# Expert blocks of the first 12 halves placed directly behind attention, with the rest of the layers between them

## The chip, the core and the metric

The kernel runs on one core of a Trainium2 chip. The metric is the time of one launch in microseconds, lower is better.

## The reference

The input is 8 images of 32 x 32 pixels with 128 channels. The parts that matter here, after a deformable convolution, work on 8192 tokens of 128 numbers:

```python
res = _local_rel_attention(x, ...)            # 8 heads, window of 65 tokens
xs = _layer_norm(x + res, ln1_g, ln1_b)
res = relu(xs @ W_lin + b_lin)
xs = _layer_norm(xs + res, ln2_g, ln2_b)
...
probs = softmax(xt @ Wr + br)                 # router, 8 experts
top_p, top_idx = top_k(probs, 2)
xn = (xt - mu) * rsqrt(var + eps)
xe = xn * ln_g[e] + ln_b[e]
h = gelu(xe @ W1[e] + b1[e])                  # 128 -> 512
y = h @ W2[e] + b2[e]                         # 512 -> 128
out = sum of the two chosen y, weighted
```

The kernel computes an expert only for the tokens routed to it: 2 x 8192 rows, gathered expert by expert and padded to blocks of 128 rows.

## The kernel before

The program has four stages behind each other: a front part with the convolution's offsets and samples, `middle`, `experts` and `combine`.

`middle` holds attention, the layers behind it and the routing. The tokens are cut into 16 halves of 512 (`NS`), each of 4 attention units; one beat `t` works on one of the 64 units (`NU`). Within a beat each engine has a fixed order written out by hand: PE computes the scores of unit t+1, turns out unit t-2, turns the exponentials of unit t (`turn`), does one or two matmuls of the layers of older halves (`layers`) and then `mix` of unit t-1. ACT does the exponentials, DVE the softmax and most of the routing. The layers of a half follow its attention some beats later (`V1`, `LIN`, `C2`, `V2`: variance, linear, centring, second variance). When a half is finished, PE turns it upright, ACT lifts it out of PSUM, DVE fetches its router logits and notes its statistics. Halves are routed in groups (`PARTS`): five pairs and then six single halves. A group passes `choose` (two best experts), `mark` (one-hot), `count` (a PE matmul for running counts), `place` (slot of each row) on DVE, then Pool sends each row tile with an indirect DMA to its slot in a DRAM table `slots`, 128 row tiles in all (L1359).

The beats run on to `BEATS` = NU + 14, so that the last halves' layers and routing have no attention left beside them. At the end DVE turns the totals into a table of 136 blocks (`BLOCKS`), each one of 128 rows of one expert. SP writes 8 pad tiles behind the experts' last rows (L1310); ACT multiplies `w1` by the experts' norm gain (L1779); PE folds the norm's offset into `b1`.

`experts` then walks the 136 blocks in loops of 8. In step s, SP loads block rows (L2137, 8 buffers), PE does `turn_x(s)` (L2171), `first(s-1)` (L2178) and `second(s-2)` (L2189), DVE `copy_x(s)`, `copy_w(s)`, `add_bias(s-2)` (L2243, L2250, L2256), ACT `gelus(s)` and `scale_out(s-2)` (L2221, L2214), Pool a tick and `pick(s-2)`, an indirect DMA of the block's result to `picks` (L2157, L2159). Each engine goes through its list in order; a semaphore per stage hands over. `combine` reads `picks` and adds the two rows of a token.

## Time and profile before

| what | value |
|---|---|
| median of three runs | 1398.97 us (1395.86 to 1401.28) |
| profiled execution, its own time | 1397.11 us |
| its span | 1395.3 us |
| PE busy, share of the span | 1154.0 us, 83% |
| DVE busy | 973.0 us, 70% |
| ACT busy | 756.6 us, 54% |
| POOL busy | 719.4 us, 52% |

The span is what the profiler saw of one execution; the own time of that execution is 1.8 us longer. Busy shares are means over stages with different limits, so the rows further down are taken stage by stage.

### The profile page before, as it was taken

How to read it: one execution, taken by the hardware profiler on the slowest of the kernel's cores; microseconds unless marked ns; L12 is line 12 of the kernel's file. 1: busy time of each engine (PE TensorE's matmuls, PEld its weight loads, DVE VectorE, ACT ScalarE, POOL GpSimd, SP SyncE). 2: the span in 40 equal slices, each digit the busy share in tenths (PEclk: the TensorE clock that was granted, in tenths of full speed). 3: DMA queues.
4: the chain of work that ended last, by engine and by line, in shares of the span. 5: the costliest groups of instructions: out<-in, count | busy, mean ns of one | idle time of the engine just before them, and what ended most of it. 6: DMA issues, size and time to landing. Idle time of an engine off the chain costs nothing. (4 is left out here: it accounts for less than half of the span.)

```text
span 1395.3 us, 41344 instructions
## 1 busy us (share of the span) xinstructions
PE 1154.0 (83%) x13398; PEld 775.1 (56%) x13399; DVE 973.0 (70%) x2338; ACT 756.6 (54%) x1970; POOL 719.4 (52%) x844
## 2 busy tenths in 40 slices
PE   3983498989999898899978879887672999999965
PEld 1552144444444444566656556555452999999953
DVE  4996889899898864567777777788664444444425
ACT  1221545455555533578867767676441777777740
POOL 3000287778778784012156645566663555655540
PEclk9997599999999999899999999999755999999985
DMA  3000000000000002221111212112212222222228
GB/s 132 0 0 25 25 1 1 0 0 0 0 0 0 0 1 86 64 47 30 43 46 45 52 32 69 49 48 54 97 38 57 62 67 67 67 68 66 69 85 317
DMA packets 67555, 66.63 MB, mean 48 GB/s; under 512 B 13135, under 2 KB 57167, under 8 KB 67175
## 3 DMA queue, kind: packets, MB, share of 16 engines
q1 hardware_dynamic: 56679, 43.14, 11.4%
q0 software_dynamic: 8448, 17.58, 3.9%
q10 hardware_dynamic: 2304, 4.20, 0.8%
q8 instruction: 85, 1.39, 0.4%
q14 instruction: 39, 0.32, 0.1%
HBM read 29.93 MB, written 23.00 MB: 38 GB/s over the span
## 5 line engine op out<-in xcount | busy, mean ns | idle before, releaser
L2221 ACT ACTIVATE e_hT<-e_ph,e_b 128x128 f32<-128x128 f32 x544 | 155.0, 368 | 77.3 <-PE e_ph L2178 77.3
L1652 ACT ACTIVATE a_E<-a_E,a_nm 128x96 f32<-128x96 f32 x512 | 148.8, 364 | 88.6 <-DVE a_nm L1842 87.0
L474 POOL TENSOR_TENSOR s_pc<-s_wide,VP 128x512 f32<-128x512 f32 x112 | 143.1, 1278 | 61.4 <-ACT s_wide L553 55.4
L707 PE MATMUL s_pbc<-s_AT,s_sel 120*128 120x512 bf16 x400 | 134.7, 387 | 31.7 <-ACT s_wide L553 17.0
L465 POOL TENSOR_TENSOR s_acc<-s_acc,s_pb 128x512 f32<-128x512 f32 x112 | 142.3, 1270 | 22.0 <-DVE s_pb L636 21.5
L2189 PE MATMUL e_py<-e_shared,e_hT 128*128 x1088 | 151.3, 282 | 1.4 <-ACT e_hT L2221 0.8
L718 PE MATMUL s_pout<-s_pa,s_opT 128*128 128x512 f32 x288 | 151.7, 608 | 0.0
L2178 PE MATMUL e_ph<-e_xT,e_w1s 128*128 128x128 f32 x1088 | 148.4, 280 | 0.3 <-DVE e_w1s L2250 0.2
L1359 POOL DMA_INDIRECT slots<-m_pay,m_pos x128 | 126.1, 985 | 41.7 <-issue 40.7
L2159 POOL DMA_INDIRECT picks<-e_yw,e_rows x136 | 135.0, 993 | 22.6 <-POOL e_tick L2157 21.0
L2178 PEld LDWEIGHTS e_ph<-e_xT,e_w1s 128*128 128x128 f32 x1088 | 134.5, 195 | 2.5 <-issue 1.4
L2189 PEld LDWEIGHTS e_py<-e_shared,e_hT 128*128 128x128 f32 x1088 | 132.7, 192 | 5.1 <-issue 3.3
L553 ACT ACTIVATE s_wide<-s_pbc 128x512 f32<-128x512 f32 x112 | 66.4, 593 | 115.7 <-PE s_pbc L707 115.7
L636 DVE TENSOR_TENSOR s_pb<-s_pbc,VP 128x512 f32<-128x512 f32 x144 | 98.3, 683 | 27.8 <-PE s_pbc L707 27.8
L723 PE MATMUL s_pout<-s_pc,s_opT 128*128 128x512 f32 x224 | 114.7, 593 | 0.0
L707 PEld LDWEIGHTS s_pbc<-s_AT,s_sel 120*128 120x128 bf16 x400 | 38.3, 98 | 131.2 <-issue 55.8
L636 DVE TENSOR_TENSOR s_pa<-s_pbc,VP 128x512 f32<-128x512 f32 x144 | 98.5, 684 | 12.3 <-PE s_pbc L707 11.8
L2250 DVE COPY e_w1s<-e_w 128x512 f32 x136 | 59.7, 439 | 67.9 <-issue 67.9
L2256 DVE TENSOR_TENSOR e_yb<-e_py,e_b 128x128 f32<-128x128 f32 x136 | 39.7, 292 | 76.9 <-PE e_py L2189 76.6
L1467 PE MATMUL a_ps<-e_shared,a_Q 32*32 32x96 f32 x4096 | 66.7, 255 | 21.5 <-issue 5.8
L1836 DVE SCALAR_TENSOR_TENSOR a_E<-a_ps,a_bias 128x768 f32<-128x768 f32 x64 | 61.1, 955 | 29.3 <-PE a_ps L1467 29.1
L2157 POOL TENSOR_TENSOR e_tick<-e_tick 1x1 f32<-1x1 f32 x136 | 24.9, 183 | 100.3 <-ACT e_yw L2214 100.2
(271 smaller groups left out, 2408.9 us busy)
## 6 DMA issues: line engine op xcount, KB each, us to landing
a_V<-a_VT SPq DMA_DIRECT2D x176, 68.0 KB, 2.5
e_rows<-slots SPq DMA_DIRECT2D x136, 66.0 KB, 1.8
c_y<-picks SPq DMA_DIRECT2D x16, 512.0 KB, 6.0
X<-in_x SPq DMA_DIRECT2D x8, 512.0 KB, 8.3
out<-c_o ACTq DMA_DIRECT2D x16, 256.0 KB, 5.1
picks<-e_yw,e_rows POOLq DMA_INDIRECT x136, 2.3
e_w<-in_w SPq DMA_DIRECT2D x1, 2048.0 KB, 8.0
slots<-m_pay,m_pos POOLq DMA_INDIRECT x128
```

The source lines that it names most:

```text
L465: nc.gpsimd.tensor_tensor(acc[j][:], before, prod_b[b % 3][:], ALU.add)\
L474: nc.gpsimd.tensor_tensor(prod_c[k][:].rearrange("p (a b) -> p a b", a=HALF), wide[k][:].rearrange("p (a b) -> p a b", a=HALF), window(n, ...
L636: dve.tensor_tensor(out[:].rearrange("p (a b) -> p a b", a=HALF), p_bc[bank_of["spread", t]][:].rearrange("p (a b) -> p a b", a=HALF), win ...
L707: pe.matmul(p_bc[bank_of["spread", t]][:], sel[:, t % 5, :], AT[j][:, t // 5, :], start=True, stop=True).then_inc(bc, 1)
L718: pe.matmul(p_out[j][:], opT[:], prod_a[a % 3][:], start=(a == 0), stop=False)\
L723: pe.matmul(p_out[j][:], opT[:], prod_c[(j * NC + i) % 2][:], start=False, stop=False)\
L1359: nc.gpsimd.indirect_dma_start(out=slots, out_offset=bass.IndirectOffsetOnAxis(ap=pos[:, c, a + k:a + k + 1].bitcast(U32), axis=0), in_=pa ...
L1652: act.activation(E[t % 2][:, o, :], E[t % 2][:, o, :], ACT.Exp, bias=nm[:, t % 2, o:o + 1]).then_inc(powered, 1)
L2159: nc.gpsimd.indirect_dma_start(out=picks, out_offset=bass.IndirectOffsetOnAxis(ap=rows[j][:, P:P + 1].bitcast(U32), axis=0), in_=yw[j][:], ...
L2178: last = pe.matmul(p_h[j % 2][:, q * P:(q + 1) * P], w1s[j % 2][:, q, :], xT[j % 2][:], start=True, stop=True)
L2189: last = pe.matmul(p_y[j % 2][:, 0:P], hT[j % 2][:, q, :], w2[:, bass.ds(e, 1), q * P:(q + 1) * P].rearrange("p o h -> p (o h)"), start=(q ...
L2221: ins = act.activation(hT[j % 2][:, q, :], p_h[j % 2][:, q * P:(q + 1) * P], ACT.Gelu, bias=b1[:, bass.ds(e, 1), q:q + 1].rearrange("p o h ...
```

## The change

`SPLIT` = 12 cuts the tokens into phase 0 (halves 0 to 11, at most 104 blocks) and phase 1 (halves 12 to 15, at most 40 blocks). Each phase has its own `slots`, `picks`, totals, pads and block table, so there are 144 blocks instead of 136. The beats end at 64. `experts` is gone; its stages stand in `middle` behind the beats. The first 88 steps (`UNROLLED`) are written out, and ahead of each an engine runs `between(s)`: what was left of attention, of the layers of halves 14 and 15, of the upright turning of halves 12 to 15, and the routing of the two groups (12, 13) and (14, 15). Groups (10,) and (11,) are turned earlier, and the totals and the table of phase 0 are made in beats 61 and 62 (`totals` lays the block number on partitions, PE transposes the two columns, `tables` copies them). The fold of `b1` moves into eight beats from 52 on (`FOLD`). The sends of phase 1 go one at a time between the picks of steps 20 to 82; their rows are normalised by DVE (`rows_by_vector`, two tiles per step) instead of Pool. Two square roots and two softmax exponentials go to Pool as `pow`. ACT no longer scales `w1`; `copy_w` multiplies by the gain in each block. `turn_x` waits for the last `copy_x` (one PSUM buffer `p_x`), `second` for the last `add_bias` (one `p_y`). `w2` is loaded in two parts, during the last beats. The pads of phase 1 stand on SP's queue between the loads of blocks 87 and 88. Eight more spare pads are written at the start of `middle`.

```diff
+SPLIT = 12
+PART = (SPLIT * CH, TOK - SPLIT * CH)
+REGION = tuple(n + P for n in PART)
+PBLOCKS = tuple(2 * n // P + EXPERTS for n in PART)
+BLOCKS = sum(PBLOCKS)
...
+    GA = GRP - 2
+    UNROLLED = 88
+    FOLD = {52: 0, 53: 1, 55: 2, 57: 3, 58: 4, 59: 5, 60: 6, 61: 7}
+    NTAB = 16
...
     def turn_beat(h):
-        return 7 + US * h + (8 if h <= 10 else 7 if h == 11 else 6 if h == 12 else 5)
+        return 7 + US * h + (8 if h < 10 else 7 if h == 10 else 5)
...
         last = PARTS[g][-1]
-        steps = (0, 1, 2, 3, 4) if last < 12 else (0, 1, 2, 2, 3) if last == 12 else (0, 0, 1, 1, 2)
+        steps = (0, 1, 2, 3, 4) if last < 10 else (0, 1, 2, 2, 3) if last == 10 else (1, 1, 2, 2, 3)
         return turn_beat(last) + 2 + steps[what]
...
+        w1s = [cut(at_w + j * HID, HID) for j in range(2)]
...
+        p_h, p_x, p_y = (p_s[:, 1], p_s[:, 2]), p_s[:, 3], wide(0)
...
+                def pads(ph):
+                    sp.wait_ge(final, 2 * ph + 1)
+                    for e in range(EXPERTS):
+                        row = sp.value_load(end[0:1, e:e + 1], min_val=0, max_val=SLOTS[ph] - P)
+                        sp.dma_start(slots[ph][bass.ds(row, P), :], d["c_pad"][ph, e].bitcast(F32))\
+                          .then_inc(padded, 16)
+                def complete(ph):
+                    sp.wait_ge(padded, 16 * (PADS + EXPERTS + ph * EXPERTS))
+                    sp.wait_ge(final, 2 * ph + 2)
+                    for j in range(2):
+                        sp.wait_ge(sent[j], 16 * 2 * TPC * (NS if ph else SPLIT) // 2)
+                def load(ph, b, j):
+                    row = sp.value_load(table[0:1, 0, bass.ds(b, 1)], min_val=0, max_val=SLOTS[ph] - P)
+                    sp.dma_start(block_rows[j], slots[ph][bass.ds(row, P), :]).then_inc(rows_in[j], 16)
...
+                sp.wait_ge(bias_out, 8)
+                sp.dma_start(ew.w2[:, 0:half], d["w2"][:, 0:half]).then_inc(w2_in, 16)
+                pads(0)
                 sp.wait_ge(scored, NU)
-                sp.dma_start(ew.w2, d["w2"]).then_inc(w2_in, 16)
-                sp.wait_ge(final, 1)
-                for e in range(EXPERTS):
-                    row = sp.value_load(end[0:1, e:e + 1], min_val=0, max_val=SLOTS - P)
-                    sp.dma_start(slots[bass.ds(row, P), :], d["c_pad"][e].bitcast(F32)).then_inc(padded, 16)
-                sp.wait_ge(padded, 16 * PADS)
+                sp.dma_start(ew.w2[:, half:], d["w2"][:, half:]).then_inc(w2_in, 16)
+                complete(0)
+                sp.wait_ge(scaled1, 11)
+                for b in range(NBX):
+                    load(0, b, b)
+                with sp.Fori(1, UNROLLED // NBX) as i:
+                    for j in range(NBX):
+                        sp.wait_ge(gone[j], i * 16)
+                        load(0, i * NBX + j, j)
+                pads(1)
+                with sp.Fori(UNROLLED // NBX, PBLOCKS[0] // NBX) as i:
+                    for j in range(NBX):
+                        sp.wait_ge(gone[j], i * 16)
+                        load(0, i * NBX + j, j)
+                complete(1)
+                with sp.Fori(PBLOCKS[0] // NBX, BLOCKS // NBX) as i:
+                    for j in range(NBX):
+                        sp.wait_ge(gone[j], i * 16)
+                        load(1, i * NBX + j, j)
...
+                def send_one(g, i):
+                    a = home(PARTS[g][0])
...
+                          .then_inc(ticked, 1)
+                    nc.gpsimd.indirect_dma_start(
+                        out=slots[1], out_offset=bass.IndirectOffsetOnAxis(
+                            ap=pos[:, c, a + k:a + k + 1].bitcast(U32), axis=0),
+                        in_=pay[c][:, a + k, :], in_offset=None).then_inc(sent[a // NT], 16)
...
+                def between(s):
+                    if s == 8:
+                        root(GA)
+                    if s == 11:
+                        power_of(GA)
+                    if s == 20:
+                        root(GA + 1)
+                    if s == 23:
+                        power_of(GA + 1)
+                    if 20 <= s < 52 and s % 2 == 0:
+                        send_one(GA, (s - 20) // 2)
+                    if 52 <= s < 84 and s % 2 == 0:
+                        send_one(GA + 1, (s - 52) // 2)
...
+                def turn_x(s, j, i):
+                    pe.wait_ge(rows_in[j], (i + 1) * 16)
+                    if not isinstance(s, int) or s:
+                        pe.wait_ge(x_out, s)
+                    pe.transpose(p_x[:, 0:P], block_rows[j][:, 0:P], ident[:]).then_inc(x_turned, 1)
...
+                def second(b, j):
+                    e = pe.value_load(table[0:1, 1, bass.ds(b, 1)], min_val=0, max_val=EXPERTS - 1)
+                    pe.wait_ge(gelu, b + 1)
+                    if not isinstance(b, int) or b:
+                        pe.wait_ge(y_biased, b)
+                    for q in range(HC):
...
+                def between(s):
+                    if s == 0:
+                        emptied(NU - 1)
+                        turn_out(NU - 2)
+                        mix(NU - 1)
+                    if s == 1:
+                        turn_out(NU - 1)
+                        linear(14)
+                    if s == 2:
+                        pe.wait_ge(pt_dve, NU)
+                        pe.wait_ge(w2_in, 32)
+                    if s == 3:
+                        product(("o", 0, 15))
+                        upright_tail(12)
+                    if s == 4:
+                        pe.wait_ge(clipped, 15)
+                        centre2(14)
+                    if s == 5:
+                        upright_tail(13)
+                    if s == 6:
+                        pe.wait_ge(kept2, 15)
+                        var2(14)
+                        pe.wait_ge(dve_took, taken(("o", 0, 15)))
+                        var1(15, p_m[:])
+                    if s == 9:
+                        pe.wait_ge(inverted2, 2 * 14 + 1)
+                        linear(15)
+                        upright_tail(14)
+                    if s == 12:
+                        pe.wait_ge(clipped, 16)
+                        centre2(15)
+                    if s == 13:
+                        pe.wait_ge(inverted1, 2 * 15 + 1)
+                        counts(GA, p_m)
+                    if s == 14:
+                        pe.wait_ge(kept2, 16)
+                        var2(15)
+                    if s == 17:
+                        upright_tail(15)
+                    if s == 25:
+                        pe.wait_ge(route, routed(GA) + 9)
+                        counts(GA + 1, p_m)
+                    if s == 40:
+                        pe.wait_ge(route, routed(GA + 1) + 9)
+                        lists(1, p_m)
                 def layers(t):
                     if t + 1 < NU:
...
+                for s in range(UNROLLED):
+                    between(s)
+                    if s == 0:
+                        pe.wait_ge(final, 2)
+                    step(s, s % NBX, s // NBX)
+                pe.wait_ge(final, 4)
...
                     roots(t)
-                act.wait_ge(folded, EXPERTS)
-                for e in range(EXPERTS):
-                    act.activation(ew.w1[:, e, :], ew.w1[:, e, :], ACT.Copy, scale=ew.lng[:, e:e + 1])\
-                       .then_inc(scaled_w, 1)
-                act.wait_ge(scaled_w, EXPERTS)
...
+                def between(s):
+                    if s == 0:
+                        copy_out(NU - 2)
+                    if s == 2:
+                        copy_out(NU - 1)
+                        clip(14)
+                    if s == 4:
+                        lift_tail(12)
+                    if s == 5:
+                        squares2(14)
+                        square(15)
+                    if s == 6:
+                        lift_tail(13)
+                    if s == 7:
+                        log2(14)
+                        log1(15, p_m[:])
+                        exp2(14)
+                        exp1(15)
+                    if s == 10:
+                        clip(15)
+                        lift_tail(14)
+                    if s == 13:
+                        squares2(15)
+                    if s == 15:
+                        log2(15)
+                        exp2(15)
+                    if s == 18:
+                        lift_tail(15)
+                act.wait_ge(final, 2)
+                act.wait_ge(refolded, EXPERTS)
+                for s in range(UNROLLED):
+                    between(s)
+                    step(s, s % NBX)
+                act.wait_ge(final, 4)
+                with act.Fori(UNROLLED // NBX, BLOCKS // NBX) as i:
+                    for j in range(NBX):
+                        step(i * NBX + j, j)
...
+                def rows_by_vector(g, k):
+                    a = home(PARTS[g][0]) + k
+                    dve.wait_ge(shifted, g + 1)
+                    for c in (1, 0):
+                        last = dve.tensor_scalar(pay[c][:, a, 0:P], pay[0][:, a, 0:P], inv[:, 1, a:a + 1],
+                                                 nb[:, a:a + 1], ALU.mult, ALU.add)
+                    last.then_inc(rowed, 1)
...
+                def refold(e):
+                    dve.wait_ge(folded, e + 1)
+                    dve.tensor_tensor(ew.b1[:, e], ew.b1[:, e], p_s[:, 2, 0:HC], ALU.add).then_inc(refolded, 1)
+                def copy_x(b, j):
+                    dve.wait_ge(x_turned, b + 1)
+                    dve.tensor_copy(xT[j % 2], p_x[:, 0:P]).then_inc(x_out, 1)
+                def copy_w(b, j):
+                    e = dve.value_load(table[0:1, 1, bass.ds(b, 1)], min_val=0, max_val=EXPERTS - 1)
+                    dve.wait_ge(x_turned, b + 1)
+                    dve.tensor_scalar(w1s[j % 2], ew.w1[:, bass.ds(e, 1), :].rearrange("p o h -> p (o h)"),
+                                      ew.lng[:, bass.ds(e, 1)], None, ALU.mult).then_inc(w_out, 1)
+                def add_bias(b, j):
+                    e = dve.value_load(table[0:1, 1, bass.ds(b, 1)], min_val=0, max_val=EXPERTS - 1)
...
+                def between(s):
+                    if s == 0:
+                        scale(NU - 1)
+                        scale_first(14)
+                    if s == 3:
+                        join(14)
+                    if s == 4:
+                        take(("o", 0, 15))
+                        fetch_tail(12)
+                    if s == 5:
+                        note(12)
+                    if s == 6:
+                        fetch_tail(13)
+                    if s == 7:
+                        note(13)
+                    if s == 8:
+                        close(14)
+                        scale_first(15)
+                    if s == 10:
+                        fetch_tail(14)
+                        choose(GA)
+                    if s == 11:
+                        join(15)
+                        note(14)
+                    if s == 12:
+                        mark(GA)
+                    if s == 14:
+                        count(GA, p_m)
+                    if s == 15:
+                        place(GA)
+                    if s == 16:
+                        close(15)
+                    if 16 <= s < 20:
+                        for k in (2 * (s - 16), 2 * (s - 16) + 1):
+                            rows_by_vector(GA, k)
+                    if s == 18:
+                        fetch_tail(15)
+                    if s == 19:
+                        note(15)
+                    if s == 22:
+                        choose(GA + 1)
+                    if s == 24:
+                        mark(GA + 1)
+                    if s == 26:
+                        count(GA + 1, p_m)
+                    if s == 28:
+                        place(GA + 1)
+                    if 29 <= s < 33:
+                        for k in (2 * (s - 29), 2 * (s - 29) + 1):
+                            rows_by_vector(GA + 1, k)
+                    if s == 38:
+                        totals(1)
+                    if s == 41:
+                        tables(1, p_m)
                 first_normed(0)
...
+                for s in range(UNROLLED):
+                    between(s)
+                    step(s, s % NBX)
+                dve.wait_ge(final, 4)
+                with dve.Fori(UNROLLED // NBX, BLOCKS // NBX) as i:
+                    for j in range(NBX):
```

## Rows read from the trace of the kernel before

**Rows 1.** PE timeline, mix of beats 61 and 64: start, us

```profile
980.79 1.04 PE L1498 MATMUL a_po<-a_V,a_PT 96*32 96x17 f32 x64
...
1001.74 0.89 PE L1498 MATMUL a_po<-a_V,a_PT 96*32 96x17 f32 x64
```

**Rows 2.** SP transfers and turn_x: ns min/median/max, first and last start

```profile
L1310 SPq DMA_DIRECT2D slots<-in_c_pad x8: 517/526/638, 1049.3 to 1058.9; - x8
...
DMA to landing us min/median/max: 2.1/2.2/2.5
...
L2137 SPq DMA_DIRECT2D e_rows<-slots x136: 337/338/379, 1068.2 to 1338.3; - x136
L2171 PE MATMUL e_px<-k_ident,e_rows x136: 272/273/477, 1070.1 to 1341.7; 128*128 128x128 f32 x136
...
DMA to landing us min/median/max: 1.7/1.9/3.7
```

**Rows 3.** Window of 68.40 us behind attention, all engines (columns in its head)

```profile
core 0: us, PE busy (x) PEld busy (x) DVE busy (x) ACT busy (x) POOL busy (x), PEclk, DMA share, GB/s
1001.70:1070.10 68.40, 31.88 (x177) 24.64 (x176) 42.25 (x242) 22.61 (x50) 43.41 (x58) 0.57 0.15 46
```

**Rows 4.** Timeline of one loop step of the expert blocks: start, us

```profile
1334.07 1.06 PE L2178 MATMUL e_ph<-e_xT,e_w1s 128*128 128x128 f32 x8
...
1334.47 0.28 DVE L2243 COPY e_xT<-e_px 128x128 f32<-128x128 f32 x1
...
1335.23 0.45 DVE L2250 COPY e_w1s<-e_w 128x512 f32 x1 [0.47 <-issue]
...
1335.26 1.14 ACT L2221 ACTIVATE e_hT<-e_ph,e_b 128x128 f32<-128x128 f32 x4 [0.47 <-PE e_ph L2178]
...
1336.01 1.06 PE L2178 MATMUL e_ph<-e_xT,e_w1s 128*128 128x128 f32 x8
...
1336.27 0.41 ACT L2214 ACTIVATE e_yw<-e_yb,e_rows 128x128 f32<-128x128 f32 x1
```

**Rows 5.** Tile e_xT on DVE, window 1070:1082.1: duration ns, first and last start

```profile
L2243 DVE COPY e_xT<-e_px x5: 281/291/292, 1070.6 to 1082.0; 128x128 f32<-128x128 f32 x5
```

**Rows 6.** Timeline of ACT, ahead of the first block

```profile
1074.13 1.28 ACT L2221 ACT_TABLE_LOAD   x1 [25.10 <-PE e_ph L2178]
1075.43 2.17 ACT L2221 ACTIVATE e_hT<-e_ph,e_b 128x128 f32<-128x128 f32 x8
```

**Rows 7.** Windows: two beats of attention, columns as in rows 3

```profile
934.46:940.21 5.75, 4.10 (x143) 3.32 (x144) 3.95 (x9) 3.78 (x12) 5.75 (x13) 1.00 0.07 16
940.21:949.15 8.94, 6.67 (x152) 4.11 (x152) 8.20 (x38) 6.01 (x18) 2.70 (x5) 1.00 0.01 3
```

**Rows 8.** Windows on DVE: choose, mark and place of a group of 8 tiles

```profile
925.25:926.61 1.36, 1.26 (x14) 1.00 0.22 51
931.70:934.46 2.76, 2.66 (x22) 1.00 0.47 107
944.89:948.49 3.60, 3.22 (x23) 1.00 0.02 5
```

**Rows 9.** Timeline of ACT, squares of the second norm of one half

```profile
952.20 0.66 ACT L1705 ACTIVATE l_sq<-a_ps,l_b1c 128x512 f32<-128x512 f32 x1
952.77 0.76 ACT L1706 ACTIVATE l_c2g<-a_ps,l_b1cg,l_vec 128x512 f32<-128x512 f32 x1
```

**Rows 10.** Groups by line on DVE, window 1001.7:1070.1: busy us, mean ns

```profile
L1899 DVE BATCH_NORM_STATS2 m_stats<-m_pay 128x6 f32<-128x128 f32 x12 | 2.6, 278 | 0.0
L1886 DVE SCALAR_TENSOR_TENSOR X<-l_z,l_vec,X 128x512 f32<-128x512 f32 x2 | 1.5, 752 | 0.1
L1883 DVE TENSOR_TENSOR l_z<-l_c2g,l_sq 128x512 f32<-128x512 f32 x2 | 1.4, 715 | 0.8 <-ACT l_sq L1725 0.8
```

**Rows 11.** Tile l_ling: duration ns min/median/max, first and last start

```profile
L1800 DVE TENSOR_SCALAR l_ling<-l_lin,l_vec x1: 276/276/276, 545.8 to 545.8; 128x128 f32<-128x128 f32 x1
```

**Rows 12.** Page, part 5: busy us, mean ns, idle before

```profile
L2159 POOL DMA_INDIRECT picks<-e_yw,e_rows x136 | 135.0, 993 | 22.6 <-POOL e_tick L2157 21.0
```

582 lines of the change are left out of this document (308 added, 274 removed).

## Prediction

> **What bounds the kernel now.** I read the page first, then the timeline of PE around the end of attention, one window over the stretch behind it, the timeline of one block step, and last the single tiles and lines that the change moves. The last `mix` of attention starts at 1001.74 [rows 1], and the first block is turned at 1070.1 [rows 2]. In the 68.4 us between them no engine is full: DVE is busy 42.25, PE 31.88, ACT 22.61, and PE's granted clock is 0.57 [rows 3]. This is the stretch that the change wants to fill with blocks. The blocks then run from turn_x(0) at 1070.1 to turn_x(135) at 1341.7 [rows 2], 271.6 us. In the steady loop `first` starts at 1334.07 and again at 1336.01, a step of 1.94 [rows 4]. The engines have idle stretches in such a step, but it is a ring with little give: `copy_w` ends at 1335.23 + 0.45 = 1335.68 and the next `first` starts at 1336.01, so DVE can be late by about 0.25 us (a handover of some 0.08 taken off) before PE waits. The first four steps take 11.4 us on DVE (1070.6 to 1082.0) [rows 5], with a table load of 1.28 on ACT in them [rows 6]. With turn_x(4) half a us ahead of its copy, at 1081.5, the rest average (1341.7 − 1081.5)/131 = 1.99, so a loop border adds a little to 1.94.
>
> **When the blocks start.** In the kernel before, beat 61 ends with the `mix` at 980.79 + 1.04 = 981.8 [rows 1]. In the new one, phase 0's totals stand behind that beat. The beats ahead carry more DVE work: a beat without `place` took 5.75, one with it 8.94 [rows 7], a difference near `place`'s own 3.60 [rows 8], so work put into a beat lengthens it nearly one for one. Added up to there: the routing of group (11,) ahead of its old beats (some 2.9, less than the 3.60 of 8 tiles), totals and table of some 21 small instructions (3.3, an estimate at 3.60/23 = 0.157 each, as in `place` [rows 8]), eight small refolds (1.3), less `fetch` and `note` of half 12: +7. So the totals are there at 989. Eight pads were issued from 1049.3 to 1058.9 and half a us more, 10.1 us, and land 2.2 later; the load of a block is issued in 0.34 and lands in 1.9 [rows 2]. 989 + 10.1 + 2.2 + 0.3 + 1.9 = 1003.5. That is 66.6 us ahead of 1070.1; I give it ±4.
>
> **The blocks themselves.** 144 instead of 136. Unrolled steps 87 × 1.92, the rest 56 × 2.0: 167 + 112 = 279, against 271.6: 7.4 lost. That leaves 66.6 − 7.4 = 59 us as long as nothing inserted between the steps stalls them. All now hangs on S, the stall of the inserted work; at S = 59 nothing is gained.
>
> **S, steps 0 to 21.** I walk the in-order lists of PE, ACT and DVE through these steps. Four kinds of insert cost more than their own duration.
> (1) `lift` and `fetch` at s = 4, 6, 10, 18. ACT's lift stands behind gelus(s−1), which starts 1.19 after first(s−1) [rows 4]; gelus and scale_out last till 1336.68, 1.42 more; lift is two copies out of PSUM, 0.7 (estimate, twice the 0.41 of scale_out, less overlap); fetch 0.3 on DVE; then `copy_x` to the end of `copy_w` 1334.47 to 1335.68, 1.2, and handovers of 0.2. So first(s−1) to first(s) is 5.0 instead of 1.94, +3.1 each: 12.4.
> (2) PE waits at s = 6 and 14 for both squares of the second norm, which ACT starts only behind gelus and scale_out of the step before and which take from 952.20 to 953.53, 1.33 [rows 9]: the same chain without DVE's part, +4.0 and +3.2: 7.2.
> (3) The logarithms and exponentials at s = 7 and 15 take another table than gelu: a load of 1.28 [rows 6] there and another back, twice, with four and two 512-wide operations near 0.7 [rows 9]. Some lies behind PE's turn: +6.1.
> (4) DVE's routing of one group, 1.36 + 2.76 + 3.60 = 7.7 [rows 8], has the cover of the 0.25 only: 7.6.
> The rest on DVE: two closes of 0.72 + 0.75, two joins of the same width, 12 or more statistics at 0.28 [rows 10], 16 payload rows at 0.28 [rows 11] are 2.9 + 1.5 + 3.4 + 4.5 = 12.3, less some 0.25 of cover in each of six steps: 11. Sum 44.
>
> **S, steps 22 to 41.** choose, mark and place again, 7.7, less four covers: 6.7; 4 steps of payload at 4 × 0.28 − 0.25: 3.4; totals, table and PE's two transposes 3.3. Sum 13.4.
>
> **S, the queues of SP and Pool.** The eight pads of phase 1 stand on SP between loads 87 and 88. The load of a block is issued ahead of its turn by 1341.7 − 1338.3 = 3.4 and lands in 1.9 [rows 2], a lead of 1.5. Load 88 comes 10 us late, less 1.5: 8.5. Nothing shortens it, for with 8 buffers a load can't go out sooner. Pool carries 32 sends at even steps 20 to 82: two picks and a send, each an indirect DMA of 0.99 [rows 12] with a tick or a wait of 0.3, are 3.97 per two steps against 3.84: 2 in all. `copy_w` with a pointer operand: between 0.45 as now [rows 4] (gain or loss none) and 0.68, four times the 0.28 of a 128-wide one with its fixed part counted once [rows 11]. I take 0.55, which the cover hides but for some 0.02 a step: 2 to 3, and 0 to 12 as bounds. The single buffers p_x and p_y cost nothing, since copy_x(s) is over long before turn_x(s+1) and add_bias before the next `second`; without that order it would be a wait of 0.1 a step. The spare pads at the start are hidden by the convolution. w1's scaling by ACT is gone from a stretch that it doesn't end.
>
> S = 44 + 13.4 + 8.5 + 2 + 2.5 = 70.4, so 70.4 − 59.2 = +11.2. From the profiled execution: 1397.11 + 11.2 = 1408.3; the median of the three runs is 1.9 above it, which gives 1410. What can be told from no change is about 0.5%, 7 us.
>
> The trace shows the table load at 1.28 with the first gelu straight behind it [rows 6]. The Trainium skill ("ScalarE: Activation LUTs", What ACT_TABLE_LOAD costs) counts about 2.7 us for a switch, the emptying of the engine included. By that the four switches would add up to 5.7 us more, 1416; the row decides here, and the sum goes by it.
>
> **The rivals.**
> *Faster: the inserts run beside PE's blocks.* If the engines' lists drift apart enough that only DVE's own work counts, S is its sum: two routings 15.4, norms and statistics about 7.8, payload 9, totals 3.3, which is 35.5, less 0.25 in 25 steps, 29; with SP's 8.5 and 2 of Pool it is 40, and the time 1410 − 30 = 1380. For it: DVE and ACT have idle stretches in each step [rows 4]. Against it: each hand-over between three engines is queued behind the blocks' own instructions, and there is 0.25 us of give. It decides at S under 52.
> *The same: S near 59.* The fetches cost half (PE's `first` of the step before overlaps the lift) and the pads land sooner: 1399. It needs just 11 us less of stall than I count.
> *Much slower: the clock.* Behind attention the granted clock was 0.57, with PE busy 31.88 of 68.4 [rows 3]; in the beats it was 1.00 with PE busy 4.10 of 5.75 [rows 7]. In the stretched steps 2 to 22 PE has 2.2 us of work in some 4: between those two. If it falls to the lower of its two levels (1.2 GHz), a step's PE work of 1.92 becomes 3.84, and ten steps so are +19: 1429. The Trainium skill ("TensorE: Matmul & The Clock Gate", HAM oscillation — how this bites in real kernels) describes a matmul loop that goes to the lower clock again in each round because its operands come late. By that rule it is this rival that happens; the trace of before has no stretch of this kind, so I hold it open.
> *No phase split in effect.* If the loads of phase 0 wait for late sends of group (11,), the blocks start at 1015 or later: +12, 1422. Pool's sends end behind the pads only if they take over 1.3 each; it is the smallest.
>
> **How the numbers follow.** My case (S 60 to 80) has 0.33, the clock 0.14, late sends 0.03, the same 0.25, faster 0.25. Within 0.5% of 1399 is 1392 to 1406; 0.03 of my own case, its lower end, lies in it. So faster 0.25, same 0.28, slower 0.47. The prediction is 1410. For 8 in 10 the range leaves out the lowest tenth (below the DVE-only sum of 1380 by little) and the highest (clock and late sends together): 1383 to 1430. My case alone is 1400 to 1420.
>
> **What would show it.** Right, if turn_x(0) lies near 1003; if the distance of `first` to `first` is near 5 at steps 4, 6, 10 and 18 and 5 to 7 at 5, 8 and 14; if step 22 is reached some 85 us after turn_x(0); if PE idles about 8 us for the rows of block 88, with pads on SP's queue ahead; if steps behind 90 take 1.9 to 2.0. The number is wrong if steps 2 to 22 average near 3 us (then it is faster), if the granted clock in them is under 0.8 (then slower), or if the steady step is above 2.0, which 100 steps turn into 5 us and more: `copy_w`, or Pool's pick behind a send, would show as the releaser of `first`.

## The result and the profile after

The changed kernel takes 1450.69 us (median of four runs, 1444.87 to 1458.28), against 1399.01 before: 1.037 times the time, with a 95% interval of 1.032 to 1.043. The forecast was 1410 with a range to 1430: the sign was right, the size was not. The profiled execution of the changed kernel took 1458.28, the longest of the four, with a span of 1456.5.

I cut both spans at the same places: the turning of the first and of the 53rd and 62nd unit of attention, the first and the last turned block. The windows of the kernel before first (columns in the head):

```profile
core 0: us, PE busy (x) PEld busy (x) DVE busy (x) ACT busy (x) POOL busy (x), PEclk, DMA share, GB/s
921.29:984.50 63.21, 48.85 (x1312) 33.99 (x1311) 51.32 (x195) 41.36 (x120) 36.99 (x52) 0.95 0.20 52
984.50:1070.10 85.60, 42.07 (x341) 31.64 (x339) 54.59 (x293) 30.11 (x71) 53.84 (x73) 0.62 0.21 67
1070.10:1341.70 271.60, 269.71 (x2272) 263.45 (x2273) 126.15 (x402) 191.30 (x667) 153.85 (x262) 0.98 0.24 65
1341.70:1395.30 53.60, 22.95 (x107) 16.11 (x105) 22.83 (x38) 4.33 (x15) 6.10 (x11) 0.58 0.67 243
```

and of the changed kernel, where the blocks are cut at steps 22, 42, 87 and 90 (columns as above):

```profile
0.00:570.61 570.61, 463.08 (x1701) 225.05 (x1703) 458.31 (x755) 234.08 (x387) 315.71 (x271) 0.94 0.06 20
570.61:932.42 361.81, 313.66 (x7682) 207.94 (x7681) 262.30 (x660) 255.62 (x711) 153.64 (x181) 0.94 0.18 45
932.42:1012.15 79.73, 64.82 (x1364) 48.81 (x1363) 57.45 (x235) 44.13 (x128) 42.46 (x59) 0.76 0.21 59
1012.15:1028.20 16.05, 8.35 (x218) 5.46 (x216) 8.24 (x20) 6.45 (x17) 3.68 (x4) 0.82 0.45 138
1028.20:1118.50 90.30, 64.11 (x403) 54.09 (x404) 43.06 (x186) 47.74 (x130) 25.28 (x37) 0.89 0.11 30
1118.50:1178.00 59.50, 47.38 (x349) 45.30 (x348) 33.40 (x151) 28.83 (x102) 38.94 (x54) 0.86 0.19 57
1178.00:1271.80 93.80, 87.98 (x767) 85.89 (x765) 45.61 (x136) 64.56 (x226) 76.17 (x114) 1.00 0.28 81
1271.80:1288.80 17.00, 7.89 (x53) 7.70 (x52) 3.25 (x9) 4.27 (x17) 4.21 (x7) 0.70 0.24 64
1288.80:1396.00 107.20, 106.86 (x903) 104.33 (x902) 52.71 (x159) 76.01 (x267) 62.05 (x106) 1.00 0.23 65
1396.00:1456.50 60.50, 23.08 (x107) 16.21 (x106) 22.95 (x38) 4.32 (x15) 5.96 (x11) 0.56 0.61 215
```

| stretch | before, us | after, us | difference | forecast |
|---|---|---|---|---|
| start to the turn of unit 0 | 565.0 | 570.6 | +5.6 | 0 |
| units 0 to 52 | 356.3 | 361.8 | +5.5 | 0 |
| units 53 to 61 | 63.2 | 79.7 | +16.5 | +7 |
| unit 62 to turn_x(0) | 85.6 | 16.0 | -69.6 | -73.6 |
| turn_x(0) to the last turn_x | 271.6 | 367.9 | +96.3 | +77.8 |
| last turn_x to the end | 53.6 | 60.5 | +6.9 | 0 |
| sum | 1395.3 | 1456.5 | +61.2 | +11.2 |

The first two differences are mostly this one execution: in five later kernels whose edits lie behind the beats (e2, e3 and e13 to e15), unit 0 was turned at 567 to 569, units 0 to 52 took 355 to 364, and turn_x(0) lay at 1018.5 to 1026.1 instead of 1028.2. That is also most of what the profiled execution lies above the median. The other four rows are the change; in those five kernels units 53 to 61 took 78.9 to 82.3.

The row that answers to `turn_x` in [rows 2] (nanoseconds min/median/max, first and last start), the landing of a block's load, and SP's queue ahead of the first block:

```profile
L1691 PE MATMUL a_ps<-k_ident,XA x144: 272/273/472, 1028.2 to 1396.0; 128*128 128x128 f32 x144
```

```profile
DMA to landing us min/median/max: 1.7/1.8/4.8
```

```profile
1010.80 10.10 SPq L1349 DMA_DIRECT2D slots<-in_c_pad  x8
1020.95 0.58 SPq L1368 DMA_DIRECT2D e_shared<-in_w  x1
1023.20 6.25 SPq L1360 DMA_DIRECT2D XA<-slots  x6
```

The pads of phase 0 are issued in 10.1 us as in [rows 2], but from 1010.8, not from 989; behind them the second half of w2 is loaded (1020.95), and the first block, issued at 1023.2, is there only at 1028.15, when its turn starts; the longest landing of all loads is 4.8. The forecast took the usual 1.9.

In the blocks the last 53 steps take 107.2 us, 2.02 each, and the 45 steps behind step 42 take 93.8, 2.08 each. Most of the loss is in the first 42 steps: 149.8 us, where 42 bare steps of 1.89 (the written-out steps between inserts) would be 79.4. The difference, 70.4, is what the forecast called S, for these steps alone; that its S for the whole kernel was 70.4 too is chance.

### The profile page after: what moved, and what is told of

Read it like the earlier page. It is cut to its first block and busy times, and to the rows that moved or that the text cites. A ratio compares the mean times of both kernels' runs of the same rounds, so it can differ in the third digit from the quotient of the medians.

```text
span 1456.5 us, 41454 instructions
## 1 busy us (share of the span) xinstructions
PE 1187.2 (82%) x13530; PEld 800.8 (55%) x13531; DVE 987.3 (68%) x2345; ACT 766.0 (53%) x1992; POOL 728.1 (50%) x840
## 5 line engine op out<-in xcount | busy, mean ns | idle before, releaser
L2064 ACT ACTIVATE XA<-a_ps,e_b 128x128 f32<-128x128 f32 x576 | 164.8, 369 | 143.5 <-PE a_ps L1697 142.9
L477 POOL TENSOR_TENSOR s_pc<-s_wide,VP 128x512 f32<-128x512 f32 x112 | 143.0, 1277 | 61.2 <-ACT s_wide L556 55.4
L1697 PE MATMUL a_ps<-XA 128*128 128x128 f32 x1152 | 161.0, 285 | 5.4 <-DVE XA L2396 5.3
L1707 PE MATMUL a_pt<-e_shared,XA 128*128 x1152 | 163.0, 286 | 2.0 <-ACT XA L2064 1.3
L1471 POOL DMA_INDIRECT picks<-XA x144 | 143.0, 993 | 35.0 <-issue 25.0
L468 POOL TENSOR_TENSOR s_acc<-s_acc,s_pb 128x512 f32<-128x512 f32 x112 | 142.2, 1270 | 22.1 <-DVE s_pb L639 21.7
L1697 PEld LDWEIGHTS a_ps<-XA 128*128 128x128 f32 x1152 | 146.2, 199 | 10.9 <-issue 10.3
L1707 PEld LDWEIGHTS a_pt<-e_shared,XA 128*128 128x128 f32 x1152 | 145.9, 199 | 4.7 <-issue 3.0
L2396 DVE TENSOR_SCALAR XA<-e_w,e_lng 128x512 f32 x144 | 72.3, 502 | 61.6 <-issue 60.8
L1438 POOL DMA_INDIRECT slots<-m_pay,m_pos x96 | 94.1, 980 | 27.7 <-issue 26.8
L2402 DVE TENSOR_TENSOR XA<-a_pt,e_b 128x128 f32<-128x128 f32 x144 | 42.0, 292 | 84.2 <-PE a_pt L1707 80.4
L1469 POOL TENSOR_TENSOR e_tick<-e_tick 1x1 f32<-1x1 f32 x144 | 28.1, 195 | 129.8 <-ACT XA L2058 128.3
```

The source lines that it names most:

```text
L468: nc.gpsimd.tensor_tensor(acc[j][:], before, prod_b[b % 3][:], ALU.add)\
L477: nc.gpsimd.tensor_tensor(prod_c[k][:].rearrange("p (a b) -> p a b", a=HALF), wide[k][:].rearrange("p (a b) -> p a b", a=HALF), window(n, ...
L1438: nc.gpsimd.indirect_dma_start(out=slots[0], out_offset=bass.IndirectOffsetOnAxis(ap=pos[:, c, a + k:a + k + 1].bitcast(U32), axis=0), in_ ...
L1471: nc.gpsimd.indirect_dma_start(out=picks[ph], out_offset=bass.IndirectOffsetOnAxis(ap=block_rows[j][:, P:P + 1].bitcast(U32), axis=0), in_ ...
L1697: last = pe.matmul(p_h[j % 2][:, q * P:(q + 1) * P], w1s[j % 2][:, q * P:(q + 1) * P], xT[j % 2], start=True, stop=True)
L1707: last = pe.matmul(p_y[:, 0:P], hT[j % 2][:, q * P:(q + 1) * P], ew.w2[:, bass.ds(e, 1), q * P:(q + 1) * P].rearrange("p o h -> p (o h)"), ...
```

## The experiments

Times are profiled spans unless it says otherwise; a single execution scatters by some 10 us, mostly ahead of the blocks, so each edit is read in its own stretch. Where nothing had been edited, steps 0 to 41 took 149.8 to 153.8 us (the changed kernel, e1 and e2): a difference of 2 us between two executions means nothing there. e1 to e4 and e13 to e15 are the changed kernel with one edit. e5 joins the edits of e1, e2 and e3, e6 and e7 are built on e5, e9 and e12 on e6. e8, e10 and e11 are built on the kernel before.

**Folds in early beats.**

```diff
-    FOLD = {52: 0, 53: 1, 55: 2, 57: 3, 58: 4, 59: 5, 60: 6, 61: 7}
+    FOLD = {8: 0, 9: 1, 12: 2, 13: 3, 16: 4, 17: 5, 20: 6, 21: 7}
```

> The eight folds of b1 stand in beats 8 to 21 instead of 52 to 61; all else is as in the changed kernel. Theory A (in the last beats DVE waits 8.4 us for PE's folds, and PE then falls to the lower clock): beats 53 to 61 shrink from 90.9 us to 78 to 82, their granted clock rises from 0.75 to 0.85 or more, and the first block is turned 8 to 12 us earlier; the time falls by as much. Rival (the routing of the two single groups on DVE alone sets these beats): they stay within 3 us of 90.9, and so does the time.

Units 53 to 61 took 74.9 us instead of 79.7, all in all 1453.3. The window of these beats:

```profile
932.90:1007.80 74.90, 53.61 (x1309) 36.84 (x1308) 57.95 (x234) 44.03 (x128) 41.07 (x58) 0.83 0.23 64
```

The result lies between the two cases: 4.8 us of these beats were the folds. The granted clock rose from 0.76 to 0.83 and PE's busy time fell from 64.8 to 53.6, yet the beats are still 11.7 longer than before. DVE is busy 57.9 there, against 51.3 before: the forecast's +7 is there as work, but DVE's idle time grew as well, from 11.9 to 17.0 (22.3 with the folds). The whole did not get shorter, for 1453.3 lies above the median of the changed kernel. In the six kernels with the folds in beats 8 to 21 (e1, e5, e6, e7, e9, e12) units 0 to 52 took 361.8 to 364.0 us, in the seven with the late folds 354.6 to 363.8, so some of the 4.8 may only have moved there.

**Pads spread over 16 loads.**

```diff
...
+                sp.wait_ge(final, 3)
+                for b in range(UNROLLED - 2 * NBX, UNROLLED):
+                    sp.wait_ge(gone[b % NBX], b // NBX * 16)
+                    load(0, b, b % NBX)
+                    if b % 2:
+                        pad(1, (b - (UNROLLED - 2 * NBX)) // 2)
...
-                pads(1)
```

> The eight pads of phase 1 are issued one behind every second load from block 72 to 87 instead of all between loads 87 and 88. If SP's queue is the whole cause of the hole, the step from turn 87 to 88 falls from 11.2 us to about 2 and the slow steps behind it (3.7, 2.2) to 2, and the time by 9 to 12 us. Rival (with a lead of only 1.5 us each pad of 1.26 makes its load late, and the stall is only cut into small ones): less than 4 us.

The step from turn 87 to 88 fell from 11.2 to 1.9 and the three steps from 17.0 to 6.5 us. In the changed kernel SP's queue shows the hole: eight pads in 9.7 us between two loads.

```profile
1264.15 5.16 SPq L1360 DMA_DIRECT2D XA<-slots  x4
1270.36 9.67 SPq L1349 DMA_DIRECT2D slots<-in_c_pad  x8
1281.04 5.18 SPq L1360 DMA_DIRECT2D XA<-slots  x5
```

The cause of this hole is shown, and the forecast's 8.5 for it was near.

**Fetch one step behind lift.**

```diff
-                    if s == 4:
-                        take(("o", 0, 15))
-                        fetch_tail(12)
+                    if s == 4:
+                        take(("o", 0, 15))
+                    if s == 5:
+                        fetch_tail(12)
...
```

and likewise for halves 13, 14 and 15.

> DVE fetches the router logits one step after ACT lifts them (half 13 is turned and lifted a step later too), so that copy_x and copy_w of the step no longer wait for ACT. Theory of hand-overs: about 3 us less at each of four steps, steps 0 to 22 fall from 90.4 to about 78 to 80 us. Rival (the volume of inserted work on DVE sets the stall): they stay at 88 to 92.

```profile
1022.79:1100.42 77.63, 60.49 (x404) 51.72 (x405) 42.85 (x186) 47.69 (x130) 25.17 (x37) 0.90 0.12 34
1100.42:1157.33 56.91, 45.78 (x349) 43.68 (x347) 33.52 (x151) 28.64 (x101) 39.04 (x54) 0.91 0.21 61
```

Steps 0 to 21 fell from 90.3 to 77.6 us, 12.7 where four hand-overs of 3.1 had been forecast, and steps 22 to 41 from 59.5 to 56.9. PE's idle time in these 42 steps fell from 38.3 to 28.3.

**All inserts ahead of step 0.**

```diff
                 for s in range(UNROLLED):
                     between(s)
-                    step(s, s % NBX)
+                for s in range(UNROLLED):
+                    step(s, s % NBX)
```

on every engine.

> Every engine does all its inserted work (layers, routing, sends of phase 1) ahead of step 0, and the 88 steps follow without inserts. Theory (inserts between the steps stall the blocks by about as much as they take by themselves): the inserts alone take 60 to 75 us, and the time is that of the changed kernel within 12 us. Rival (interleaving hides half of the work or more beside the blocks): the time is 30 us or more above the changed kernel.

1445.6 us, 10.9 less than the profiled execution with the inserts between the steps, but in its own time (1447.39) only 3.3 less than the median of the changed kernel. turn_x(0) comes at 1073.2, about where it was before; steps 0 to 21 still have a hole of 15 us, in which Pool does the 32 sends ahead of its first pick; and steps 22 to 41 take 41.0 instead of 59.5. As a whole, the interleaving hides nothing that shows: it costs about as much as it covers. The 45 steps behind step 42 have no sends here, and still take 90.5 instead of 93.8:

```profile
1177.20:1267.70 90.50, 87.75 (x767) 85.90 (x766) 44.90 (x136) 64.47 (x227) 53.75 (x91) 1.00 0.25 69
DMA to landing us min/median/max: 1.8/1.9/3.9
```

The second line is of the loads of block rows in this stretch. Its six slow steps (over 2.2 us) are those in which the last part of a row load landed 2.4 to 3.9 us after its issue, each beside a 16 KB packet of the queue that loads instructions. Five of the eight slow steps of the changed kernel in this stretch have such a late load too. That the written-out code is the cause is not shown, but the sends are no more than 3 to 4 us of the loss there.

**The three edits together**, those of e1, e2 and e3.

> The three edits together: folds in beats 8 to 21, pads spread over 16 loads, fetch one step behind lift. If they act on separate stalls, their gains add: 4.8 us in beats 53 to 61, 10.5 at block 88 and 15 in steps 0 to 41, a profiled span of 1456.5 - 30 = 1423 to 1428. Rival (a stall removed comes back at the next waiting engine): 1432 or more.

1425.8, within the range given, and the gains add: 6.0 in units 53 to 61, 14.7 in steps 0 to 41 and 10.5 at block 88.

**The weights one block ahead.**

```diff
-                    for back, stage in ((0, copy_x), (0, copy_w), (2, add_bias)):
+                    for back, stage in ((0, copy_x), (-1, copy_w), (2, add_bias)):
```

with four buffers for w1s (and four for yb, to make room).

> As e5, and DVE copies the weights of block s+1 in step s (four buffers for w1s, four for yb), so that only copy_x of a block lies between turn_x and first and DVE may be about 1.2 us late instead of 0.25 before PE waits. Theory (the inserts stall because the ring of a step has no give): steps 0 to 41, some 134 us in e5, fall by 15 to 25 us. Rival (the inserted work fills DVE or hands over between engines, and give doesn't help): less than 6 us.

```profile
1020.58:1097.48 76.90, 61.53 (x403) 53.29 (x404) 43.00 (x186) 48.09 (x132) 25.40 (x37) 0.88 0.12 34
1097.48:1150.90 53.42, 44.25 (x348) 42.53 (x347) 33.46 (x151) 28.35 (x100) 39.41 (x54) 0.94 0.22 64
```

1413.5, but not by the theory: steps 0 to 21 are unchanged (76.9, 76.2 in e5), steps 22 to 41 gain 5.5, and the 53 steps behind step 90 gain 4.4 of their 107.1. So the lack of give on DVE was a small part of the first stretch.

**Matmuls that nothing reads, in beats 59 to 61.**

```diff
+                    if t in {59: 12, 60: 4, 61: 6}:
...
+                        for _ in range({59: 12, 60: 4, 61: 6}[t]):
+                            pe.matmul(p_m[:, 0:P], ident[:], ident[:], start=True, stop=True)
```

> As e5, with 12, 4 and 6 matmuls of 128 columns, whose results nothing reads, ahead of PE's wait for DVE in beats 59, 60 and 61. Theory (these beats are long because PE, idle behind DVE's routing, falls to the lower clock): the granted clock in them rises from about 0.65 to 0.9 and beats 59 to 61, 32 us in the changed kernel, shrink by 5 to 9. Rival (the clock costs nothing there, DVE's list alone sets the beats): the same within 2 us, or longer by the added matmuls.

Units 53 to 61 took 74.1 us (73.7 in e5). The granted clock didn't rise either: in beat 59 it was 0.76 in both, with PE busy 8.47 instead of 5.80 of some 11.2 us (e5 first):

```profile
977.44:988.57 11.13, 5.80 (x140) 3.54 (x140) 8.84 (x37) 6.81 (x20) 8.19 (x12) 0.76 0.45 142
978.31:989.50 11.19, 8.47 (x164) 6.27 (x164) 8.84 (x37) 6.86 (x20) 8.19 (x12) 0.76 0.47 145
```

So the run doesn't say what a higher clock would give; it says that in beat 59 PE has room, and that something else sets its length.

**Single PSUM buffers and the multiplying copy in the kernel before.**

```diff
-        p_x = [ps(nc, st, f"e_px{j}") for j in range(2)]
+        p_x = [ps(nc, st, "e_px")] * 2
...
-                    dve.tensor_copy(w1s[j % 2][:].rearrange("p q h -> p (q h)"),
...
+                    dve.tensor_scalar(w1s[j % 2][:].rearrange("p q h -> p (q h)"),
...
+                                      ew.lng[:, bass.ds(e, 1)], None, ALU.mult).then_inc(w_out, 1)
```

p_y likewise, `turn_x` waits for the last copy_x and `second` for the last add_bias, and ACT no longer scales w1.

> The kernel before with three parts of the change alone: one PSUM buffer each for p_x and p_y with their waits, and copy_w multiplying by the gain in each block (w1 is no longer scaled by ACT). The steady step is 1.99 before. If these parts cost nothing: 1.99 and a time within 3 us of before. Rival (the 0.49 of the multiplying copy and the extra waits slow the loop): 2.02 to 2.05 a step, 4 to 8 us over 136 blocks.

turn_x(0) to turn_x(135) took 279.4 us instead of 271.6: 7.8, 0.06 a step, between the forecast's 2.5 and its upper bound of 12. The three parts were not told apart. The whole took 1411.32 against 1396.94 of the kernel before beside it, with turn_x(0) at 1076.6 instead of 1070.1. The copy takes 509 ns with the pointer operand, 440 before:

```profile
L2247 DVE TENSOR_SCALAR e_w1s<-e_w,e_lng 128x512 f32 x117 | 59.5, 509 | 64.4 <-issue 64.4
```

**No other table between the gelus.**

```diff
-                    act.activation(sq2[:], p_s[:, 0], ACT.Ln, bias=eps[:]).then_inc(inverted2, 1)
+                    act.activation(sq2[:], p_s[:, 0], ACT.Copy if h >= 14 else ACT.Ln, **({} if h >= 14 else dict(bias=eps[:]))).then_inc(inverted2, 1)
```

and so for `exp2`, and for `log1` and `exp1` of half 15. This kernel leaves out the norms of these two halves.

> As e6, and the logarithms and exponentials of halves 14 and 15 at steps 7 and 15 are plain copies of the same size on ACT, so that no other table is loaded between the gelus (the norms of these two halves, and with them their routing, are left out of the computation). e6 shows three loads of 1.28 around step 7 and an 11.7 us step from turn 8 to 9. Theory (the loads stand on the path): steps 0 to 22 fall from 76.9 us by 6 to 8 (six loads are 7.7). Rival (PE waits there for the chain ACT, DVE, PE and not for the loads): less than 3.

Steps 0 to 21 took 74.3 instead of the 76.9 of e6, and 22 to 41 52.2 instead of 53.4: 3.8 us in all and 2.6 in the steps with the loads, the rival. The timeline of the changed kernel shows why the loads weigh less than they last. ACT at steps 7 and 8, then PE (start, us, [idle before, releaser]; the lines between them are left out):

```profile
1058.75 1.28 ACT L1951 ACT_TABLE_LOAD   x1
1061.33 1.28 ACT L1955 ACT_TABLE_LOAD   x1
1063.79 1.28 ACT L2064 ACT_TABLE_LOAD   x1
1065.08 1.14 ACT L2064 ACTIVATE XA<-a_ps,e_b 128x128 f32<-128x128 f32 x4
```

```profile
1060.19 1.06 PE L1707 MATMUL a_pt<-e_shared,XA 128*128 x8
1065.57 2.05 PE L1654 MATMUL a_ps<-l_xs,l_ling 128*128 128x512 f32 x2 [4.31 <-DVE l_xs L2201]
```

ACT is held for 6.3 us with three loads in it (the forecast had two), and PE stands for 4.3: DVE's `scale_first` waits for the exponential and PE's `linear` for DVE, so that without the loads the chain through three engines remains, shorter by what the loads took.

**The weights one block ahead in the kernel before, and then its steps written out.** The first edit is that of e6 (without the smaller yb), the second:

```diff
...
-                with pe.Fori(1, BLOCKS // NBX) as i:
-                    for j in range(NBX):
-                        step(i * NBX + j, j, i)
+                for s in range(BLOCKS):
+                    step(s, s % NBX, s // NBX)
```

on PE, ACT and DVE.

> The kernel before, with DVE copying the weights of block s+1 in step s (four buffers). If the missing give costs something at each loop border of the kernel before too: the step falls from 1.99 to about 1.94, as behind block 90 of e6 (102.7 us for 53 steps), and the time by 5 to 8 us. Rival (PE is the bound in the loop and nothing is gained): within 2 us.

> As e10, with the 136 steps of PE, ACT and DVE written out. Steps written out took 1.90 in the changed kernel where nothing stood between them: 8 to 12 us less than before. Rival (code that is not a loop has to be loaded, and that costs as much as the borders): no gain over e10.

1388.94 us against 1399.60, a ratio of 0.990 (0.988 to 0.993), and 1389.18, 0.992 (0.989 to 0.995): both beat both kernels. turn_x(0) to turn_x(135) fell from 271.6 to 258.9 and 260.5 us, more than the 5 to 8 that I had expected of e10, and writing the steps out gave nothing more. In the step of e10 `copy_w` lies behind `first`, and a step takes 1.89 where [rows 4] have 1.94 (the lines between them are left out):

```profile
1333.78 0.43 DVE L2249 COPY e_w1s<-e_w 128x512 f32 x1 [0.29 <-issue]
1334.70 1.06 PE L2178 MATMUL e_ph<-e_xT,e_w1s 128*128 128x128 f32 x8
1336.59 1.06 PE L2178 MATMUL e_ph<-e_xT,e_w1s 128*128 128x128 f32 x8
```

**The inserts moved apart.**

```diff
-                    if s == 9:
+                    if s == 12:
                         pe.wait_ge(inverted2, 2 * 14 + 1)
                         linear(15)
                         upright_tail(14)
...
```

> As e6, with what follows the logarithms of step 7 moved apart: each engine's part stands two to four steps behind the part of another engine that it waits for (for example scale_first of half 15 from step 8 to 10, linear of half 15 from 9 to 12, its second variance from 14 to 18, the last routing from 22-41 to 28-48). No instruction is added or left out. Theory (in the first 22 steps it is the waits of one engine for another's insert, queued behind a block's own work, that stall PE): steps 0 to 42, 130.3 us in e6, fall by 12 to 20. Rival (the stall is the inserted work itself, wherever it stands): less than 4.

```profile
1020.86:1096.94 76.08, 58.27 (x396) 51.57 (x397) 41.24 (x170) 47.40 (x130) 25.42 (x37) 0.90 0.13 35
1096.94:1148.91 51.97, 43.40 (x353) 41.55 (x353) 32.53 (x147) 28.66 (x101) 38.94 (x54) 0.97 0.23 64
```

128.1 us for steps 0 to 41 (130.3 in e6), with 4.6 lost again behind step 42; 1416.33 us in the median, 1.010 times before (1.006 to 1.014). My theory that it is the short distance between the inserts that stalls PE falls with it, for this arrangement at least: some inserts now stand behind step 42, and the sum up to step 87 is no shorter. PE is idle 128.1 - 101.7 = 26.4 us there, against 130.3 - 105.8 = 24.5 in e6: its wait of 6.2 for `scale_first` of half 15 is gone, and one of 5.7 for the gelus that ACT does behind the logarithms has come in its place.

**More work on one engine.** The inserted matmuls of linear, centre2, var2 and upright done twice; 25 more small operations on DVE (its edit below); 25 copies on ACT in the same way.

```diff
+                    if s in more:
+                        dve.wait_ge(extra, more.index(s))
+                        dve.tensor_scalar(spare[:], ident[:], 0.5, 1.0, ALU.mult, ALU.add).then_inc(extra, 1)
```

> The changed kernel, with the inserted matmuls of linear, centre2, var2 (halves 14 and 15) and of the upright turning (halves 12 to 15) done twice, 12 to 15 us more on PE in steps 0 to 17 by the groups of the changed kernel. If PE's own inserts stall the blocks one for one (PE is busy 270 of 272 us in the blocks of the kernel before): steps 0 to 41 rise from 150 us by 11 to 16. If PE only waits for other engines there: by less than 5.

> The changed kernel, with one more tensor_scalar of 128x128 (0.28 us) on DVE ahead of 25 steps between 3 and 38 that have inserts, 7 us in all, written to a tile that nothing reads. If the ring has no give for DVE: steps 0 to 41 rise by 5 to 8 us. If PE's own inserts are the bound: by less than 2.

> The changed kernel, with one more copy of 128x128 (0.41 us) on ACT ahead of the same 25 steps, 10 us in all, written to a tile that nothing reads. If ACT's inserts stall one for one: steps 0 to 41 rise by 8 to 11 us; if its idle 0.4 us of a step takes them: by less than 3.

Steps 0 to 41 took 157.1, 149.3 and 155.1 us. The same stretch without additions was 149.8, 151.8 and 153.8 (the changed kernel, e1 and e2), 151.8 in the mean. So 13.2 us more on PE (by the groups of lines, 32.5 of inserted matmuls instead of 19.3) cost some 5, between the two cases of the expectation, and all of it in steps 0 to 21. 5.6 on DVE cost nothing that shows. The 3.3 for 8.0 on ACT are hardly more than the scatter. The stretch of e13:

```profile
1018.49:1175.54 157.05, 117.25 (x793) 101.54 (x794) 77.29 (x337) 76.39 (x230) 64.23 (x91) 0.90 0.14 39
```

PE is idle for 39.8 us in it, 38.3 in the changed kernel: the added matmuls did not go into PE's waits. What shrank is the rest of its busy time, from 92.2 to 84.8, with the granted clock at 0.90 where the two parts of the changed kernel have 0.89 and 0.86. So PE's own work is neither added in full nor hidden.

## Why the prediction failed, point by point

The forecast falls 50.0 us short of this execution (61.2 against 11.2) and 40.7 short of the median. Of the 50.0, 24.6 lie ahead of the first block (11.1 of them in the two stretches that are mostly this execution), 18.5 in the blocks and 6.9 behind them. Three steps failed: the blocks start later; S has no term for PE's own inserted matmuls, nor for Pool's square roots; and the end was taken as unchanged.

**When the blocks start: the step that failed first.** turn_x(0) was put at 1003.5 ± 4 and came at 1028.2, or at 1018.5 to 1026.1 in the five other kernels: 15 to 25 us off. Of this the beats are 10. "Work put into a beat lengthens it nearly one for one" held for DVE's work (+6.1 busy), but the beats grew by 16.5, for DVE stood idle 10 us longer there. About half of that are the folds, which I had put down as 1.3 us of small operations on DVE: they made it wait 6.4 us for PE and were 4.8 of the time (e1). What the other half waits for was not tested. The first load, landing beside the second half of w2, took 3 us more than the median (2 to 3 in e13 to e15); that w2 is the cause was not tested. The rival of late sends gave about this start (1015 or later), but it isn't what happened: the last send of phase 0 goes out at 1015.8, ahead of the last pads.

**The stall of the inserts.** I forecast 44 + 13.4 = 57.4 us for steps 0 to 41 and 70.4 came: 48.7 in steps 0 to 21, 21.7 in steps 22 to 41. That is nearer than it deserves, since the forecast was built of hand-overs and work on ACT and DVE, and had no matmul in it. On PE's own timeline the 149.8 us are 111.5 busy and 38.3 idle. PE's waits, from the view of waits for the 42 steps (the wait for the rows of the first block and two of less than 1 us left out):

```profile
engine line waited for: us in total, times, longest us
PE a_ps L1691 <- DVE XA L2391: 20.4, 9, 5.0
PE a_ps L1697 <- DVE XA L2396: 5.3, 11, 0.8
PE a_ps L1654 <- DVE l_xs L2201: 4.3, 1, 4.3
PE a_ps L1662 <- ACT l_c2g L1947: 3.6, 2, 1.8
PE a_pt L1684 <- DVE m_LR L2231: 1.7, 1, 1.7
PE a_pt L1707 <- ACT XA L2064: 1.3, 1, 1.3
```

Most of them are for DVE. The first line is `turn_x` waiting for the last `copy_x`, the wait that comes with the single buffer p_x, which I had put at nothing. Whether PE would have stood as long at `first` with two buffers was not tested in the changed kernel.

Of the busy time, the inserted matmuls (linear, centring, variances, upright turning, the last projection, counts) sum to 19.3 by the groups of lines; the rest, 92.2, is 12.8 above 42 steps at 1.89, with the granted clock at 0.89 and 0.86. So 70 = 38 waits + 19 own work + 13, an estimate of what the lower clock took. The term that was missing is PE's own inserted work, in a loop in which PE is busy 269.7 of 271.6 us. This is where the time went; it does not say what the stretch would gain without that work, since 13.2 us more of it cost 5 in e13, and e10 took 12.7 us out of a loop that looked full.

**Pool's square roots.** The longest of the waits, 5.0 us, is at step 22, and it starts on Pool. `choose` of the last group needs the square root that Pool now does as `pow`:

```profile
1120.80 2.93 POOL L1446 TENSOR_TENSOR m_inv<-m_spread,m_minus 128x16 f32<-128x16 f32 x1
1123.76 0.17 DVE L2258 SCALAR_TENSOR_TENSOR m_nb<-m_mv,m_inv 128x8 f32<-128x8 f32 x1 [4.61 <-POOL m_inv L1446]
```

In the kernel before ACT does it in two operations of 0.2. Here it begins behind a pick, takes 2.93, and DVE stands for 4.61; the step from turn 22 to 23 takes 7.0. The forecast named no price for it. These 5 us are more than half of the 8.3 by which steps 22 to 41 were priced too low. No run moved it away.

**The clock rival** happened in part: no stretch fell to the lower level throughout, and the 13 us are below the 19 that I gave it. The Trainium skill ("TensorE: Matmul & The Clock Gate", HAM oscillation — how this bites in real kernels) describes PE going to the lower clock where operands come late. The trace agrees in kind, with 0.86 to 0.89 in the stretched steps and 0.70 around the hole at block 88, and 1.00 in the 45 steps behind step 42.

**What held.** The fetch hand-overs (12.4 forecast, 12.7 in e3), the pads of phase 1 (8.5 forecast; the hole cost 9.3 in one step, 10.5 with the steps behind it, e2), Pool's sends as a small loss (3 to 4, e4; 2 was forecast). But the steps behind 42 lost 7.4 where the sends and `copy_w` together were given 4.5, for without the sends most of it stays (e4). For the tables I counted four loads and six operations as 6.1. There were six loads, and without them 3.8 us were saved; the operations stayed in e9, so the whole of this term was not measured. The Trainium skill ("ScalarE: Activation LUTs", What ACT_TABLE_LOAD costs) counts some 2.7 us a switch, the emptying of the engine included. Each load here lasted 1.28 with the next activation straight behind it, so the row decides. Two slips in the working are too small to matter: the routing of 7.7 less the cover of 0.25 is 7.5 and not 7.6, and the hand-over of 0.08 behind that 0.25 is in no row.

**The end of the kernel.** I took the same tail for both. It is 6.9 longer: the last pick goes out at 1403.86 and `combine` starts to read at 1415.83, 12.0 later, where the kernel before has 5.3. In e4, with the same instructions in another order, it is 5.9 (1399.59 to 1405.52):

```profile
1403.86 0.98 POOL L1471 DMA_INDIRECT picks<-XA  x1 [0.16 <-issue]
...
1415.83 1.29 SPq L2574 DMA_DIRECT2D c_y<-picks  x3
```

In the gap stands a drain instruction of Pool, at the end of the block of engine programs; semaphores hold the other engines until it is over, and only then `combine` begins. Its rows in the changed kernel, in e4 and in the kernel before (ns min/median/max, first and last start):

```profile
L1303 POOLq DRAIN  x1: 9215/9215/9215, 1406.4 to 1406.4; - x1
L1303 POOLq DRAIN  x1: 3172/3172/3172, 1402.1 to 1402.1; - x1
L2132 POOLq DRAIN  x1: 2507/2507/2507, 1352.0 to 1352.0; - x1
```

The drain is 6.7 us longer than before, which is nearly all of the 6.9. It takes 9.2 in every kernel built on the changed one but e4, which does all sends ahead of the first pick. Why the mixed order makes it long is not shown.

**What stays open** besides: how the 38 us of waits split. e3, e6 and e9 took 15, 5 and 4 us out of the stretch, the spacing of e12 nothing that lasted, and the additions of e14 and e15 cost less than half of their own time. That points to several chains side by side, of which none alone ends the stall; it is not shown which.

## What to carry to other kernels

Before work is moved between the steps of a loop, look at the engine that the loop keeps busiest: here PE was busy for 99% of it, and the forecast had no term for PE's part of the moved work. Put a price on the moved instructions of every engine, Pool too (a square root of 2.9 us held a step up by 5), on its queue's own issues (eight pads between two loads were 10 us) and on what the move leaves behind (folds and routing now inside the beats were 16 us). Then ask which engine's list each of them stands behind: the waits were as large as all the rest. A stall found in the experiment can be worth more elsewhere than in the change: giving the weights' copy one block of lead, tried for the inserts, made the kernel before 1% faster.

## What the runs showed that I had not expected

A steady loop step of 1.94 that looked bound by PE (busy 99%) still gave 0.05 to 0.1 us a step when `copy_w` went one block ahead (271.6 to 258.9 us for the blocks), so a busy share near one didn't mean that no wait was left. A logarithm, an exponential and a gelu behind one another loaded three tables, one for each, 1.28 us every time. And 12 more matmuls in a beat with 11.2 us left the beat and its granted clock of 0.76 as they were.
